# A graph network's filter stage: GpSimd waits for every four gathers to land

**Profile.** How to read it: one execution, slowest core, us unless ns; L and a number is a source line. 1 busy time by engine, 2 the same in 40 slices (tenths; PEclk the granted TensorE clock), 3 DMA queues, 4 the chain that set the end, 5 groups by cost and what they waited for, 6 DMA issues and landing times. The chain is left out here.

```text
span 5236.0 us, 75603 instructions
## 1 busy us (share of the span) xinstructions
PE 3671.8 (70%) x20636; PEld 2936.0 (56%) x20636; DVE 2936.4 (56%) x6116; ACT 1652.1 (32%) x3756; POOL 2638.9 (50%) x2622
## 2 busy tenths in 40 slices
PE   7882409655888988932603999937999857787178
PEld 6662207544777777722402888826777646666155
DVE  8783537133788877844104899933333455545563
ACT  5562102100232322310202677713333313333033
POOL 0055455545777777745555777740000057777400
PEclk6585659877999999965756999968999978878679
DMA  4044424445999999932503888831000037767300
GB/s 73 20 157 136 134 59 139 143 149 185 294 309 291 311 303 297 287 103 43 166 17 111 243 250 246 247 102 57 1 0 0 4 113 198 196 193 199 118 13 25
DMA packets 645575, 776.44 MB, mean 148 GB/s; under 512 B 153542, under 2 KB 566713, under 8 KB 641658
## 3 DMA queue, kind: packets, MB, share of 16 engines
q0 software_dynamic: 121024, 313.54, 19.8%
q1 hardware_dynamic: 357748, 286.50, 19.4%
q10 hardware_dynamic: 166630, 174.25, 10.8%
HBM read 506.00 MB, written 272.30 MB: 149 GB/s over the span
## 5 line engine op out<-in xcount | busy, mean ns | idle before, releaser
L1987 POOL DMA_INDIRECT a_far<-kv_table,a_index x416 | 496.1, 1193 | 164.0 <-issue 123.7
L1428 POOL DMA_INDIRECT by_dst<-dst_row,place x416 | 410.3, 986 | 303.0 <-issue 124.3
L2300 POOL DMA_INDIRECT a_far<-src_table,a_index x416 | 456.0, 1096 | 132.3 <-issue 122.5
L2566 POOL DMA_INDIRECT fl_far<-x_table,fl_index x416 | 442.5, 1064 | 143.4 <-issue 126.7
L2021 PE MATMUL ps<-a_w,a_edge_t 128*128 128x256 f32 x1664 | 413.5, 393 | 0.0
L2603 PE MATMUL ps<-fl_w,fl_hid 128*128 128x256 f32 x1664 | 399.4, 383 | 14.7 <-ACT ps L2675 12.8
L230 PE MATMUL ps<-const_sb,xn_sb 128*128 128x128 f32 x350 | 59.3, 343 | 494.1 <-DVE xn_sb L219 494.1
L3271 POOL DMA_INDIRECT starts<-p_near,p_at x25 | 24.3, 974 | 708.0 <-DMA starts<-p_zero 692.6
L2603 PEld LDWEIGHTS ps<-fl_w,fl_hid 128*128 128x128 f32 x1664 | 310.4, 191 | 60.0 <-issue 20.2
L230 PEld LDWEIGHTS ps<-const_sb,xn_sb 128*128 128x128 f32 x350 | 52.8, 179 | 501.4 <-DVE xn_sb L219 496.8
L2021 PEld LDWEIGHTS ps<-a_w,a_edge_t 128*128 128x128 f32 x1664 | 312.7, 198 | 36.7
(11 more groups left out here) (528 smaller groups left out, 9458.9 us busy)
## 6 DMA issues: line engine op xcount, KB each, us to landing
partial<-a_out ACTq DMA_DIRECT2D x208, 546.0 KB, 4.3
a_edge<-by_dst SPq DMA_DIRECT2D x104, 516.0 KB, 6.9
partial_f<-fl_out ACTq DMA_DIRECT2D x26, 2056.0 KB
dst_row<-in_edge_attr SPq DMA_DIRECT2D x52, 1024.0 KB, 5.7
xn_sb<-q_table SPq DMA_DIRECT2D x416, 128.0 KB
fl_keys<-key_rows SPq DMA_DIRECT2D x26, 1024.0 KB
a_keys<-local_rows SPq DMA_DIRECT2D x104, 128.0 KB, 7.2
xt<-partial SPq DMA_DIRECT2D x14, 512.0 KB, 5.2
```

The lines of the kernel that those rows point to most:

```text
L1428: self.nc.gpsimd.indirect_dma_start(out=self.table, out_offset=bass.IndirectOffsetOnAxis(ap=self.place[:, n:n + 1], axis=0), in_=self.row[ ...
L1987: gathered[b % 4].count(nc.gpsimd.indirect_dma_start(out=far[:, b, u, :], out_offset=None, in_=kv_table, in_offset=bass.IndirectOffsetOnAx ...
L2300: gathered[b].count(nc.gpsimd.indirect_dma_start(out=far[:, b, u, :], out_offset=None, in_=src_table, in_offset=bass.IndirectOffsetOnAxis( ...
L2566: gathered[q * 4 + t // 4].count(nc.gpsimd.indirect_dma_start(out=far[:, q, t, :], out_offset=None, in_=table, in_offset=bass.IndirectOffs ...
```

**Timings so far.**

- time, median of 3 runs: 5247.42 us (5244.31 to 5260.19)
- the profiled execution: time, span: 5237.91 us, 5236.0 us
- TensorE busy over the span: 3671.8 us (70%)
- VectorE busy: 2936.4 us (56%)
- GpSimd busy: 2638.9 us (50%)
- ScalarE busy: 1652.1 us (32%)
- gathers of the filter stage: first and last start: 2841.5 us, 3411.3 us

**Task.**

```python
def _L2_gnn_ref(x, rbf, Wf1, bf1, Wf2, bf2, Wu1, bu1, Wu2, bu2, gamma, beta, ei):
    ...
    row, col = (ei[0], ei[1])
    filt = jax.nn.silu(rbf @ Wf1 + bf1) @ Wf2 + bf2
    msg = x[col] * filt
    agg = jax.ops.segment_sum(msg, row, num_segments=x.shape[0])
    ...
```

**Patch.** After every fourth gather GpSimd waits on the semaphore of that group of four until all four have landed, and raises a semaphore `pool_passed` that nothing waits for. The indices, the tiles and what the other engines wait for stay as they were.

```diff
                             gathered[q * 4 + t // 4].count(nc.gpsimd.indirect_dma_start(out=far[:, q, t, :], out_offset=None, in_=table,
                                                          in_offset=bass.IndirectOffsetOnAxis(ap=index[:, q, t:t + 1], axis=0),
                                                          bounds_check=NPAD - 1, oob_is_err=False))
+                            if t % 4 == 3:
+                                gathered[q * 4 + t // 4].wait(pool, i * 64 + 64)
+                                pool.sem_inc(pool_passed, 1)
```

**Outcome.** The edit cost 8.5% of the run time.

| | before | with the change |
|---|---|---|
| time, median of 10 runs | 5246.52 us | 5692.28 us |
| ratio, 95% interval | | 1.0845, 1.0827 to 1.0864 |
| profiled execution, span | 5236.0 us | 5675.6 us |
| filter stage, first to last gather's start | 2841.5 to 3411.3: 569.8 us | 2827.4 to 3855.5: 1028.1 us |
| DMA share, a stretch of the stage | 0.87 | 0.46 |

The kernel is 446 us slower. One of the ten runs with the change took 8497.53 us and is not in the ratio. The filter stage alone grew by 458 us; in the profiled execution it began 14 us earlier, and what follows its last gather got 5 us shorter, so it holds all of the loss.

What follows compares the result with a forecast made beforehand. GpSimd's unbroken row of gathers was taken to bound the filter stage: 104 groups grow from 569 to 838 us, 269 us more, less some 10 us from the readers, on 5247 us: 5505 us, range 5410 to 5605 us.

Steps and rivals of the forecast that it cites:

- GpSimd has no spare time in this stage: Filter stage: gathers and their issue fill 569 us on GpSimd without a pause, leaving no spare time for a wait.
- A group of four takes its gathers, three issues and a landing: Filter stage: four gathers, three issues and a landing take 8.1 us, 104 groups 838 us in place of 569.
- A landing takes 2.9 us: Wait after each fourth gather: landing estimated at 2.9 us, between 1.95 and 3.66 us, replacing 0.30 us of issue.
- A lower TensorE clock stays off the path: Filter stage: TensorE, DVE and ScalarE have idle time inside; a lower TensorE clock would only use up some of it.
- The readers give back 10 us: Filter stage: readers, now waiting for every group, give back some 10 us of the lead that GpSimd had.

**Why the prediction had the direction right and the size wrong.**

The main cause of the 446 us is the landing time of the gathers, put between groups that GpSimd had issued without a pause; the prediction took it at 2.9 us, and GpSimd's wait was 4.6 us. GpSimd waited 103 times for its own gathers, 471.7 us in all, where it had had 0.30 us of issue each time. With the wait moved one group back, so that four gathers were always under way, the kernel took 5347.62 us beside 5262.13: 360 of the 446 us came back although nearly all the waits stayed.

- **GpSimd has no spare time in this stage: right.** Before, it issued gathers for 570 us on end, and TensorE was busy for 97 us of 100. The stage grew by 458 us, its idle time on GpSimd by 445 us and the gathers' own busy time by 15 us.
- **A group of four takes its gathers, three issues and a landing: right in form.** With the measured terms it is 4 x 1.10 + 3 x 0.30 + 4.6 = 9.9 us, times 104 some 1030 us; 1028 us were measured. Predicted were 8.1 us and 838 us.
- **A landing takes 2.9 us: the step that failed.** GpSimd's wait was 4.6 us, and the 1.7 us a group that were missing are 175 of the 190 us between 838 and 1028; longer gathers are the other 15. The 2.9 us were put between two rows: a scatter's 1.95 us, from a stretch with little else on the DMA engines, and 3.66 us from the last gather's end of the stage's first group to VectorE's reading it, beside the first load of keys. Neither row had a store beside it, and the second tells when VectorE can go on: with the wait, GpSimd went on 4.29 us after that same group. The argument was that the DMA engines would be less busy once the gathers are spread. They were, 0.46 in place of 0.87, but a mean share does not price a landing. Each chunk stores 2 MB and loads 1 MB of keys in bursts, and the groups behind them waited 7.5 and 5.0 us, the other two 3.0 and 2.8. With a sixteenth of the store the stage was 122 us shorter, with a sixteenth of the key load too another 44. With both cut the mean wait was 3.0 us and cost 291 us. That it is close to the 2.9 us is in part luck: the rows landed 2.2 us after the last gather's end, as VectorE saw it, and 0.8 us went by before GpSimd went on. The three steps, 291, 122 and 44 us, make up the 458 us because each starts from the kernel of the one before; how the loss is shared between the transfers would be another test with the keys cut first.
- **These transfers were free before: shown.** Without the wait the same two cuts left the stage at 571.7 us against 569.8. Gathers that are many groups deep hide a slow landing; a wait behind each group makes a hidden queue visible.
- **A lower TensorE clock stays off the path: held up.** The granted clock fell from 1.00, the level of 2.4 GHz, to 0.83, a mean over times at 2.4 and at 1.2 GHz, in a stretch where TensorE's busy time fell from 97 to 68 us of 100, and the filter's matmuls took 493 us in place of 399. But TensorE sat idle for 329 us before those very matmuls, behind VectorE and the gathers, and GpSimd, which set the stage's length, waited for no other engine after its first gather.
- **The readers give back 10 us: right in kind.** From the last gather's start to the first gather of the stage after passed 23 us in place of 29, so they gave back 6.

The Trainium skill, page "DMA: Bandwidth & Descriptors", section "Anatomy of one DMA — SWDGE (gpsimd) path", gives a transfer a fixed cost of about 2.0 us plus its bytes over 436 GB/s; for the 128 KB of one gather that is an estimate of 2.3 us. The trace agrees roughly where no burst is in the way: GpSimd's shortest waits come to 2.6 us, of which VectorE saw 1.9 us as landing, both from the end of the last gather's instruction. The waits of 5.0 and 7.5 us lie outside that estimate.

**What to carry to other kernels.**

A wait right behind an engine's own DMA costs a whole landing each time, and the time until that engine goes on; if it had issued without a pause, nothing hides that. Waiting one group later, with the next group already under way, avoided four fifths of the loss here. Before pricing a landing, read it at the engine that is going to wait, list the large transfers that the stage issues in bursts and ask which group will stand behind each; the mean DMA share did not tell it here. A transfer that costs nothing in a deep pipeline can become expensive when another change makes it shallow.

**What was not expected of the hardware.**

From 3234 to 3238 no packet of a gather moved, while the store's queue had all 16 engines (698 and 583 packets in two stretches of 2 us); after that both queues moved together. GpSimd's instruction of the group's third gather had ended at 3233.73, that of the fourth at 3235.62, and where no store was under way the first packets followed 0.7 us after such an end (3203.70 and 3230.88, packets from 3204.4 and 3231.6). The Trainium skill, in the page "DMA: Bandwidth & Descriptors", section "Queues, rings and completion order", says that each DMA engine takes turns between the queues that it has work for, packet by packet. By that the gathers would have shared the engines once their work stood in their queue, which this stretch does not show; whether it stood there, or what held it back, was not tried.

The gathers became a little longer with the wait, 1099 ns on average in place of 1064. Most of the extra time is in two places of each chunk, the first gather (1.27 us on average) and the eighth (1.52 us), and with the store and the key load cut these are as long (1.27 and 1.51 us). In the chunk shown the eighth gather, at 3234.03, ran while VectorE split the next chunk's edge features; the cause stays open.
